# Attention with two score banks, joint maxima of both heads, and another order of start-up loads

## The chip, the cores and the metric

The kernel runs on all 8 cores of one Trainium2 chip. Each core computes 128 of the 1024 tokens and does the shared parts (keys, values, modulations) for itself; the cores don't talk to each other. The metric is the device time of the slowest core in microseconds. PE is TensorE, PEld its weight loads, DVE VectorE, ACT ScalarE, POOL GpSimd, SP SyncE.

## The reference

Two blocks run one after the other on `x` (1024 tokens of 128 channels), a condition vector and a context of 6404 rows. Cut to what matters:

```python
# first block: self attention, cross attention, MLP; 16 heads of 8 channels
m = silu(mod) @ ada_w + ada_b
shift_msa, scale_msa, gate_msa, shift_mlp, scale_mlp, gate_mlp = split(m, 6)
h = layer_norm(x) * (1 + scale_msa) + shift_msa
q, k, v = split(h @ qkv_w + qkv_b, 3)
x = x + (mha(q, k, v) @ self_o_w + self_o_b) * gate_msa
q = layer_norm(x, norm2_g, norm2_b) @ q_w + q_b
k, v = split(context @ kv_w + kv_b, 2)
x = x + mha(q, k, v) @ cross_o_w + cross_o_b
h = layer_norm(x) * (1 + scale_mlp) + shift_mlp
x = x + (gelu(h @ mlp_w1 + mlp_b1) @ mlp_w2 + mlp_b2) * gate_mlp
# second block: x attends once more to the normalised, modulated context
xq, xkv = ada_ln(x, t, Wss_q), ada_ln(context, t, Wss_kv)
q = xq @ Wq + bq
k, v = split(xkv @ Wkv + bkv, 2)
out = x + mha(q, k, v) @ Wp + bp
# mha(q, k, v) = softmax(q k^T / sqrt(8)) v, per head
```

## The kernel before, in words

There are three attentions: `own` (1024 keys), `cross` and `last` (6404 keys each). Heads are worked in 8 pairs, and keys in chunks of 512 and tiles of 128. A head is 8 channels wide. Keys and queries are split into bf16 parts, and all their products stand below each other as 48 rows, with 3 rows more in which the key side is 1 and the query side holds the parts of minus the maximum. So one matmul of 51 rows gives a score with the maximum already taken off. The two heads of a pair stand in partitions 0 to 50 and 64 to 114 of a key buffer (`keys`, four of them, `SLOTS`). The rows of ones are filled once, by `fill` on GpSimd (L432).

**Events.** The maxima are found by another product: 128 queries against 512 keys (L978), reduced on DVE (L755). That is an event, for one head and one chunk, in bank 4 or 5 (`M_BANK`). The first pair takes two chunks at once, in banks 0 to 3. When a pair has all its 26 partial maxima, DVE takes the maximum of both heads (L763) and cuts it into three bf16 parts in four steps that depend on each other (`cut_maxima`, L774 to L781). A "turn" event transposes the parts (L963), and DVE copies them into the queries (L748, L749). `Attention.events` lists the events: a pair's turn stands behind the first `BEHIND` events of the next pair.

**Batches.** A batch is up to four key tiles of one pair: 8 score matmuls (L994) that alternate between the heads, into two of banks 0 to 3 (`S_BANK`, by turns), one exponential of 1024 columns on ACT (L565), and 4 fp32 matmuls that sum the values (L1010, 8 records in the trace) into bank 6. `own` has 2 batches per pair, the others 13. PE's program for batch g is: one event, scores of g+1, further events, work beside the attention, sum of values of g. `events_upto` says how many events may be done by g: the maxima run `OWN_AHEAD` = 5 or `AHEAD` = 8 events ahead of need. In `cross` and `last` this look-ahead is built up one event per batch. Each event waits until DVE has reduced the one before the last.

**Work beside.** During `own` the last 6 of the 13 cross key chunks are projected (keys L919, values L929), during `cross` the last 11 chunks of `last`: row statistics (L662) and normalisation (L684) on DVE, transposes (L901) and projections on PE, evacuation on ACT (L505, L514, L522, L534), splitting on GpSimd (L465 to L469). One such chunk takes 8 batches (`STEP`). Split keys stand in `kp`, four buffers (`STORES`). They are stored to DRAM, by GpSimd's queue (L477) for cross, and SP loads them into the key buffers (L371, six transfers per pair).

**Start-up.** SP loads the small columns, the tokens, 15 of 30 weight blocks, the core's own tokens, bias rows, the placing matrix (fp32, into `probs`) and the context. DVE does statistics, then normalises 8 tiles, then the core's own tokens, then all four modulations and the gates (L858 to L864). ACT turns the placing matrix into bf16 (L603). PE makes the modulations (L1085 to L1088), transposes, projects own keys, own queries and values, then the first `EARLY` = 7 chunks of cross, which DVE splits (L720 to L722). Only then does `own` begin.

```python
            chunks = [("chunk", p, list(range(c, min(c + wide, self.chunks))), half)
                      for c in range(0, self.chunks, wide) for half in range(2)] if p < PAIRS else []
...
        ahead = min(self.extra, g + 1) if self.ramp else self.extra
        return min(len(self.events), self.turn_at[0] + 1 + ahead - (-(g + 1) * per_pair // self.per_pair))
```

## Time and profile before

| | |
|---|---|
| timed runs | 528.58, 533.36, 535.14 us; median 533.36 |
| profiled execution | 526.22 us, span 524.4 us on its slowest core (core 3) |
| spans of the eight cores | 518.5 to 524.4 us |
| mean granted clock of the cores | 0.861 to 0.880 |
| busy on core 3 | PE 439.1, DVE 389.0, ACT 304.6, POOL 97.2 us |

Busy times overlap, and PE's count its pipelined matmuls. A granted clock of 1 is 2.4 GHz. A group of rows gives the start of an item or a window, its length or busy time, and then the line of the kernel. All rows are of core 3.

### The profile page before, as it was taken

What the parts mean: (1) busy time and instruction counts of PE and PEld (TensorE: products, weight loads), DVE (VectorE), ACT (ScalarE), POOL (GpSimd) and SP (SyncE); (2) the same over time, 40 slices, a digit from 0 to 9 for tenths busy, and PEclk for the clock granted to TensorE, in tenths of its full rate; (3) what the DMA queues carried; (4) which work ended last, traced back from release to release, by engine and by line L of the source; (5) the groups of instructions that cost most, each with busy time, mean ns of one, the idle gap of its engine ahead of it and who ended that gap; (6) DMA issues with size and microseconds to landing.
All of it is one profiled execution on the core that took longest, in us unless ns stands there. A gap on an engine that the chain in (4) does not pass through costs nothing.

```text
span 524.4 us, 11137 instructions; the slowest of 8 cores (518.5 to 524.4 us)
## 1 busy us (share of the span) xinstructions
PE 439.1 (84%) x4526; PEld 205.3 (39%) x4526; DVE 389.0 (74%) x904; ACT 304.6 (58%) x381; POOL 97.2 (19%) x119
## 2 busy tenths in 40 slices
PE   1396599838889999999999988466999999999975
PEld 1374144313333444444444443321234444444432
DVE  4956879546877989899999850358769999999910
ACT  1375167612334767686777778221337677677685
POOL 5702055421300323122222221000000000000000
PEclk9998589866755999999999999655559999999999
DMA  7839425974100618636311003993006525600000
GB/s 232 274 89 161 132 59 130 177 167 104 60 1 20 101 48 145 122 75 121 77 52 42 31 31 65 138 142 49 2 1 95 79 43 71 96 3 1 1 2 6
DMA packets 16443, 42.57 MB, mean 81 GB/s; under 512 B 3668, under 2 KB 9816, under 8 KB 14728
## 3 DMA queue, kind: packets, MB, share of 16 engines
q1 hardware_dynamic: 14984, 36.94, 35.7%
q0 software_dynamic: 1408, 4.92, 3.8%
q8 instruction: 36, 0.59, 0.5%
q14 instruction: 15, 0.12, 0.1%
HBM read 31.16 MB, written 10.69 MB: 80 GB/s over the span
## 4 chain that ended last, share of the span: by engine, by line
PE 56%; DVE 28%; DMA 6%; issue 4%; ACT 4%; SPq 1%; POOL 0%; POOLq 0%; ACTq 0%; DVEq 0%
PE ps L1010 19%; DVE max_part L755 18%; PE ps L978 16%; PE ps L994 9%; PE ps L919 5%; DMA cross_k_parts<-kp 4%; DVE xh L684 4%; PE ps L929 3%; ACT probs L565 2%; DMA x<-in_x_own 2%; PE ps L901 1%; PE ps L1021 1%; DVE max_parts L774 1%; PE ps L950 1%; DVE max_parts L781 1%
## 5 line engine op out<-in xcount | busy, mean ns | idle before, releaser
L755 DVE TENSOR_REDUCE max_part<-ps 128x1 f32<-128x512 f32 (+2 forms) x422 | 280.2, 698 | 45.3 <-PE ps L978 41.8
L565 ACT ACTIVATE probs<-ps 128x1024 f32<-128x1024 f32 (+1 forms) x224 | 224.4, 1009 | 119.2 <-PE ps L994 116.6
L978 PE MATMUL ps<-keys,cross_queries 51*128 51x512 bf16 (+1 forms) x208 | 80.0, 422 | 11.8 <-DVE max_part L755 7.4
L978 PE MATMUL ps<-keys,last_queries 51*128 51x512 bf16 (+1 forms) x208 | 83.0, 438 | 7.5 <-DVE max_part L755 6.6
L1010 PE MATMUL ps<-probs,last_values 128*17 128x256 f32 x816 | 69.4, 408 | 2.2 <-ACT probs L565 1.5
L1010 PE MATMUL ps<-probs,cross_values 128*17 128x256 f32 x816 | 69.6, 408 | 1.6 <-ACT probs L565 1.5
L994 PE MATMUL ps<-last_queries,keys 51*128 51x128 bf16 x816 | 61.4, 228 | 0.5 <-DVE last_queries L749 0.5
L994 PE MATMUL ps<-cross_queries,keys 51*128 51x128 bf16 x816 | 61.2, 228 | 0.0
L978 PEld LDWEIGHTS ps<-keys,cross_queries 51*128 51x128 bf16 x208 | 18.6, 95 | 73.2 <-DVE max_part L755 49.8
L994 PEld LDWEIGHTS ps<-last_queries,keys 51*128 51x128 bf16 x816 | 40.6, 98 | 10.1 <-issue 7.6
L994 PEld LDWEIGHTS ps<-cross_queries,keys 51*128 51x128 bf16 x816 | 40.6, 98 | 10.0 <-issue 7.3
L978 PEld LDWEIGHTS ps<-keys,last_queries 51*128 51x128 bf16 x208 | 18.7, 96 | 64.6 <-DVE max_part L755 57.5
L447 POOL TENSOR_TENSOR rstd<-mv,minus_half 128x4 f32<-128x4 f32 (+2 forms) x19 | 17.4, 917 | 126.9 <-DVE mv L675 126.9
L465 POOL TENSOR_TENSOR kr<-kf,kp 128x512 f32<-128x512 f32 (+1 forms) x19 | 21.0, 1104 | 84.2 <-ACT kp L522 84.2
L789 DVE TENSOR_REDUCE num<-ps 128x16 f32<-128x64 f32 x24 | 4.2, 215 | 42.8 <-PE ps L1021 42.8
L684 DVE TENSOR_SCALAR xh<-nat,mv,rstd 128x128 f32<-128x128 f32 (+1 forms) x59 | 34.3, 776 | 0.1
L514 ACT ACTIVATE kf<-ps,cols 128x512 f32<-128x512 f32 (+1 forms) x28 | 18.9, 674 | 17.8 <-PE ps L919 17.6
L1010 PEld LDWEIGHTS ps<-probs,last_values 128*17 128x17 f32 x816 | 14.0, 97 | 24.5 <-issue 17.1
L1010 PEld LDWEIGHTS ps<-probs,cross_values 128*17 128x17 f32 x816 | 14.2, 97 | 23.8 <-issue 14.6
L522 ACT ACTIVATE kp<-ps,cols 128x512 bf16<-128x512 f32 (+1 forms) x28 | 18.7, 668 | 5.6 <-DMA cross_k_parts<-kp 5.6
L469 POOL TENSOR_TENSOR kp<-kr,kp 128x512 bf16<-128x512 f32 (+1 forms) x19 | 21.0, 1108 | 1.5
L978 PE MATMUL ps<-keys,own_queries 51*128 51x512 bf16 x32 | 13.8, 476 | 8.3 <-issue 6.4
(124 smaller groups left out, 409.4 us busy)
## 6 DMA issues: line engine op xcount, KB each, us to landing
keys<-last_k_parts SPq DMA_DIRECT2D x48, 200.1 KB, 8.6
keys<-cross_k_parts SPq DMA_DIRECT2D x24, 200.1 KB, 6.9
cross_k_parts<-kp POOLq DMA_DIRECT2D x12, 384.0 KB, 7.8
last_k_parts<-kp SPq DMA_DIRECT2D x12, 384.0 KB, 3.7
keys<-cross_k_parts SPq DMA_DIRECT2D x24, 160.0 KB, 10.5
nat<-in_ctx SPq DMA_DIRECT2D x12, 256.0 KB, 3.0
w<-in_w SPq DMA_DIRECT2D x2, 960.0 KB, 14.4
keys<-own_k_parts SPq DMA_DIRECT2D x48, 32.0 KB, 2.8
```

What stands on the lines that cost most here:

```text
L447: nc.gpsimd.tensor_tensor(rstd[:, slot, 0:tiles], mv[:, slot, 0:tiles, 1], minus_half[:, 0:tiles], ALU.pow).then_inc(sem("roots"), 1)
L465: nc.gpsimd.tensor_tensor(kr[:, i, r], kf[:, i, r], parts(0), ALU.subtract).then_inc(sem("pool_split"), 1)
L469: nc.gpsimd.tensor_tensor(parts(2), kr[:, i, r], parts(1), ALU.subtract).then_inc(split_done(c)[0], 1)
L514: nc.scalar.activation(kf[:, c.index % 2, 0:c.rows], ps[:, banks(c)[1], 0:c.rows], ACT.Identity, bias=KEYS[c.at.name][1])
L522: nc.scalar.activation(kp[:, c.index % STORES, SLOT_OF[0], 0:c.rows], ps[:, banks(c)[1], 0:c.rows], ACT.Identity, bias=KEYS[c.at.name][1]) ...
L565: nc.scalar.activation(probs[:, g % 2, :, 0:n, :].rearrange("p s t q -> p s (t q)"), src, ACT.Exp, scale=SCALE).then_inc(sem(f"{at.name}_e ...
L684: return nc.vector.tensor_scalar(target, source, mv[0:r, slot, t, 0:1], rstd[0:r, slot, t:t + 1], ALU.subtract, ALU.mult)
L755: nc.vector.tensor_reduce(max_part[:, p % 2, half, k:k + 1], src.rearrange("p b n -> p (b n)"), AX_X, ALU.max).then_inc(sem(f"{at.name}_ma ...
L919: nc.tensor.matmul(ps[:, banks(c)[1], 0:c.rows], KEYS[c.at.name][0], source(c)[:, 0:c.rows], start=True, stop=True).then_inc(sem("keyed"), 1)
L978: last = nc.tensor.matmul(ps[:, bank + k, 0:width], queries[at.name][rows_of(half), p, :], ring[n % SLOTS][rows_of(half), at.ring_at + c0: ...
L994: last = nc.tensor.matmul(ps[:, S_BANK + 2 * (g % 2) + half, n * P:(n + 1) * P], keys[rows_of(half), at.ring_at + t * P:at.ring_at + (t + ...
L1010: last = nc.tensor.matmul(ps[32 * n:32 * n + VW, O_BANK, 0:2 * P], values[at.name][:, t, p, :], probs[:, g % 2, :, n, :], start=(t < TILES ...
```

## The change

- **Scores.** Two banks (0 and 1), one per head. Per batch the scores are two steps, and so are the exponentials (512 columns each). A head's scores of g+1 wait for that head's exponential of g.
- **Maxima.** An event is a chunk of both heads: two matmuls into two neighbouring banks (2 and 3, or 4 and 5) and one reduction of both. The first pair does the same. The matmuls of an event stand between and behind the two halves of a batch's scores where both are due. Look-ahead is 4 such events, 3 for `own`. A turn stands behind 3 events of the next pair, 1 in `own`. The four cuts stand behind the first three events (`CUTS`).
- **Start-up.** The first 7 weight blocks come alone. Modulations but the first, and the gates, are made two cross chunks later, in bank 5. The placing matrix comes as bf16 by four transfers, the rows of ones by eight, so GpSimd's fills and ACT's copies go. The ones and zeros in the value buffers wait for the normalised own tokens. Twelve matmuls on the identity stand ahead of PE's program.
- **Key buffers.** `kp` has six (`STORES`).

```diff
-S_BANK, M_BANK, O_BANK, X_BANK = 0, 4, 6, 7
+S_BANK, M_BANK, O_BANK, X_BANK = 0, 2, 6, 7
-OWN_AHEAD, AHEAD = 5, 8
+OWN_AHEAD, AHEAD = 3, 4
-BEHIND = {"own": 3, "cross": 5, "last": 5}
-STORES = 4
+BEHIND = {"own": 1, "cross": 3, "last": 3}
+CUTS = [[0], [1], [2, 3]]
+STORES = 6
...
-            sp.dma_start(w[:, 0:W_EARLY, :], a["w"][:, 0:W_EARLY, :]).then_inc(sem("w_early_loaded"), 16)
+            sp.dma_start(w[:, 0:W_FIRST, :], a["w"][:, 0:W_FIRST, :]).then_inc(sem("w_first_loaded"), 16)
...
-            for r in ring:
-                fill(r[:, OWN.ring_at:], TWO_ONES, "token_rows")
...
+            pool.wait_ge(sem("own_q_normed"), 1)
             ones_and_zeros(pool, OWN, 4)
             ones_and_zeros(pool, CROSS, 4)
-            for r in ring:
-                fill(r[:, 0:OWN.ring_at], TWO_ONES, "context_rows")
...
-            def exps(at, g):
-                act.wait_ge(sem(f"{at.name}_scored"), g + 1)
-                if g >= 2:
+            def exps(at, g, half):
+                act.wait_ge(sem(f"{at.name}_scored"), 2 * g + half + 1)
+                if g >= 2 and half == 0:
...
-                nc.vector.tensor_reduce(max_part[:, p % 2, half, k:k + 1], src.rearrange("p b n -> p (b n)"), AX_X, ALU.max
+                nc.vector.tensor_reduce(max_part[:, p % 2, :, c], ps[:, bank:bank + 2, 0:at.chunk_width(c)], AX_X, ALU.max
                                         ).then_inc(sem(f"{at.name}_max_free"), 1)
-                at_chunk = 2 * k + half
-                if p >= 2 and at_chunk < 4 and at is not OWN:
-
-                    cut_maxima(at, p - 1, at_chunk)
...
+                if p >= 2 and c < len(CUTS) and at is not OWN:
+                    for j in CUTS[c]:
+                        cut_maxima(at, p - 1, j)
...
-            dve.wait_ge(sem("x_loaded"), 16)
-            token_statistics(TOKEN["own"][0])
+            dve.wait_ge(sem("mods_product"), 1)
+            make_mods(X_BANK, 0, 1)
             for c in chunks["own"]:
                 for t in range(len(c.tiles)):
                     normalise_chunk(c, t)
+            dve.wait_ge(sem("x_loaded"), 16)
+            token_statistics(TOKEN["own"][0])
             token_normalise().then_inc(sem("own_q_normed"), 1)
...
-                if g >= 2:
-
-                    pe.wait_ge(sem(f"{at.name}_exps"), g - 1)
+                if g:
+
+                    pe.wait_ge(sem(f"{at.name}_exps"), 2 * (g - 1) + half + 1)
...
+                    beside = done < at.events_upto(g) and g + 1 < at.batches and at.events[done][0] == "chunk" and (
+                        at.turn_at[(g + 1) // at.per_pair] < done)
+                    if not beside:
+                        events(min(done + 1, at.events_upto(g)))
                     if g + 1 < at.batches:
-                        scores(at, g + 1)
+                        scores(at, g + 1, 0)
+                        if beside:
+                            begin_event(at, done)
+                            half_event(at, done, 1)
+                        scores(at, g + 1, 1)
+                        if beside:
+                            half_event(at, done, 0).then_inc(sem(f"{at.name}_max_scored"), 1)
+                            done += 1
```

PE's order before, in two batches of `cross` behind the ramp (978 the maxima, 994 the scores, 1010 the sums of values, 963 a turn, 901 a chunk's transposes):

```order
L978 MATMUL ps<-keys,cross_queries 128x512
L994 MATMUL ps<-cross_queries,keys 128x128 x8
L978 MATMUL ps<-keys,cross_queries 128x512
L1010 MATMUL ps<-probs,cross_values 17x256 x4
L963 MATMUL ps<-ident,max_parts 3x128 x2
L994 MATMUL ps<-cross_queries,keys 128x128 x6
L901 MATMUL ps<-ident,xh 128x128 x4
L978 MATMUL ps<-keys,cross_queries 128x512
L1010 MATMUL ps<-probs,cross_values 17x256 x4
```

The same turn in the changed kernel, with the batches on both sides (989 the maxima, 1008 the scores, 1023 the sums, 986 the turn, 909 the transposes):

```order
L1008 MATMUL ps<-cross_queries,keys 128x128 x4
L989 MATMUL ps<-keys,cross_queries 128x512
L1008 MATMUL ps<-cross_queries,keys 128x128 x4
L989 MATMUL ps<-keys,cross_queries 128x512
L1023 MATMUL ps<-probs,cross_values 17x256 x4
L986 MATMUL ps<-ident,max_parts 3x128 x2
L1008 MATMUL ps<-cross_queries,keys 128x128 x6
L909 MATMUL ps<-ident,xh 128x128 x4
L1023 MATMUL ps<-probs,cross_values 17x256 x4
L1008 MATMUL ps<-cross_queries,keys 128x128 x4
```

The eight scores of a batch are now two fours with a maximum matmul behind each. The batch with the turn has no maximum any more.

DVE's order around that turn before (755 the reductions, 781 the last of the four cuts, 748 and 749 the copies, 662 row statistics):

```order
L755 TENSOR_REDUCE max_part<-ps 128x1
L781 TENSOR_TENSOR max_parts<-max_rest,max_parts 128x2
L755 TENSOR_REDUCE max_part<-ps 128x1
L662 BN_STATS stats<-nat 128x6
L748 COPY cross_queries<-ps 3x128
L749 COPY cross_queries<-ps 3x128
```

DVE's order there in the changed kernel, where the reduction is 756 and the copies are 751 and 752:

```order
L756 TENSOR_REDUCE max_part<-ps 128x2
L779 CAST max_parts<-max_rest 128x2
L781 TENSOR_TENSOR max_parts<-max_rest,max_parts 128x2
L665 BN_STATS stats<-nat 128x6
L751 COPY cross_queries<-ps 3x128
L752 COPY cross_queries<-ps 3x128
```

The last two cuts now follow each other behind one reduction, and the copies of the turn come next, with no reduction between.

GpSimd's order in the start-up before, from the fill of the placing matrix on:

```order
L432 MEMSET place 128x1536
L432 MEMSET keys 128x512 x4
L447 TENSOR_TENSOR rstd<-mv,minus_half 128x4 x2
L447 TENSOR_TENSOR rstd<-mv,minus_half 128x1
L326 MEMSET own_values 128x64
L321 MEMSET cross_values 128x136
L323 MEMSET cross_values 4x8
L326 MEMSET cross_values 128x400
L432 MEMSET keys 128x2752 x4
```

In the changed kernel the eight fills of `keys` are gone from that list, and a wait for the normalised own tokens stands ahead of `own_values`. SP's queue in the changed kernel has, in their place, the eight transfers of ones:

```order
L333 DMA w<-in_w 128x896
L334 DMA x<-in_x_own 128x128
L338 DMA last_values<-in_ctx_t 128x1024
L345 DMA place<-in_place 32x384 x4
L338 DMA last_values<-in_ctx_t 128x1536
L348 DMA w<-in_w 128x1024
L349 DMA wide<-in_rows 128x768
L352 DMA keys<-in_ones 3x3264 x8
L338 DMA last_values<-in_ctx_t 128x2048
L338 DMA last_values<-in_ctx_t 128x1796
L393 DMA w<-in_w 128x1920
L367 DMA own_k_parts<-kp 128x3x512 x2
```

The second piece of the weights stands behind five of the thirteen context chunks, and the own-key stores are still behind all constants.

## Rows read from the trace of the kernel before

**Rows 1.** The page: engine shares; granted clock in 40 slices of the span.
```profile
PE 439.1 (84%) x4526; PEld 205.3 (39%) x4526; DVE 389.0 (74%) x904; ACT 304.6 (58%) x381; POOL 97.2 (19%) x119
...
PEclk9998589866755999999999999655559999999999
```

**Rows 2.** Busy time by window: length, then busy (instructions), clock, DMA share, GB/s.
```profile
11.91:23.78 11.87, 4.68 (x21) 4.28 (x21) 11.87 (x9) 3.36 (x4) 11.07 (x9) 1.00 0.97 327
365.80:388.80 23.00, 20.58 (x149) 6.76 (x144) 16.05 (x25) 8.65 (x9) 0.00 (x0) 0.50 0.00 1
392.00:500.00 108.00, 105.36 (x1385) 47.31 (x1377) 99.76 (x209) 79.45 (x84) 0.00 (x0) 0.99 0.32 47
```

**Rows 3.** The chain of waits up to 120 us: start, length, what.
```profile
12.00 11.86 DVE xh L684 x8
...
25.71 3.78 PE ps L919 x4
...
42.24 9.86 DMA cross_k_parts<-kp
...
54.72 2.27 DVE max_part L755 x2
...
117.44 1.88 DMA keys<-cross_k_parts
```

**Rows 4.** Timeline of all engines: inputs, first weights, and normalisations at 115.63.
```profile
7.27 0.87 DVE L662 BATCH_NORM_STATS2 stats<-nat 128x6 f32<-128x128 f32 x4 [2.86 <-DMA nat<-in_x_all]
...
11.13 0.56 PE L1085 MATMUL ps<-silu,w 128*128 128x1 f32 x2 [11.13 <-DMA w<-in_w]
...
115.63 2.14 DVE L684 TENSOR_SCALAR xh<-nat,mv,rstd 128x128 f32<-128x128 f32 x8
```

**Rows 5.** Timeline of DVE, 45 to 55 us: idle time ahead in brackets.
```profile
48.86 0.69 DVE L720 TENSOR_TENSOR kr<-kf,kp 128x512 f32<-128x512 f32 x1 [2.88 <-ACT kp L522]
...
52.84 0.69 DVE L720 TENSOR_TENSOR kr<-kf,kp 128x512 f32<-128x512 f32 x1 [2.11 <-ACT kp L522]
```

**Rows 6.** Timeline of PE, one batch behind the ramp of last.
```profile
389.78 1.05 PE L1010 MATMUL ps<-probs,last_values 128*17 128x256 f32 x8
...
391.17 0.63 PE L978 MATMUL ps<-keys,last_queries 51*128 51x512 bf16 x1
391.27 0.53 PE L994 MATMUL ps<-last_queries,keys 51*128 51x128 bf16 x3
391.73 1.06 PE L1010 MATMUL ps<-probs,last_values 128*17 128x256 f32 x8
```

**Rows 7.** Windows of the sums of values alone (L1010): PE, PEld, clock, DMA, GB/s.
```profile
145.58:151.40 5.82, 2.11 (x16) 0.30 (x16) 0.50 0.00 0
194.36:295.22 100.86, 35.05 (x438) 7.39 (x438) 1.00 0.40 82
413.69:485.63 71.94, 32.55 (x408) 6.88 (x408) 1.00 0.35 51
```

**Rows 8.** The chain of waits in last, steady part and tail.
```profile
398.41 0.56 PE ps L1010 x8
...
413.69 1.90 DVE max_part L755 x3
...
508.42 0.35 PE ps L994 x8
...
510.49 0.35 PE ps L994 x8
```

**Rows 9.** An exponential by form (mean ns); reductions of the first pair, DVE's timeline.
```profile
L565 ACT ACTIVATE probs<-ps 128x1024 f32<-128x1024 f32 x208 | 211.4, 1024 | 115.4 <-PE ps L994 113.2
...
352.39 9.74 DVE L755 TENSOR_REDUCE max_part<-ps 128x1 f32<-128x1024 f32 x9 [1.13 <-PE ps L978]
```

**Rows 10.** Timeline of ACT, two instructions of 512 columns that follow each other.
```profile
38.48 0.69 ACT L514 ACTIVATE kf<-ps,cols 128x512 f32<-128x512 f32 x1
39.07 0.68 ACT L522 ACTIVATE kp<-ps,cols 128x512 bf16<-128x512 f32 x1
```

More of the change, by code:

```diff
@@ L741, in event @@
             def event(at, e):
-                what, p, chunks, half = at.events[e]
-                bank, n = at.maximum_bank(e)
+                what, p, c = at.events[e]
+                bank = M_BANK + 2 * (e % 2)
                 dve.wait_ge(sem(f"{at.name}_max_scored"), e + 1)
@@ L1160 @@
     shared = {
[L1161 removed]
+        "x_all": x.reshape(-1, P, P).transpose(1, 0, 2), "w": w, "cols": cols, "rows": rows, "place": place, "ones": ones, "ctx_t": context.T,
         "ctx": context[:whole].reshape(-1, P, P).transpose(1, 0, 2), "ctx_rest": context[whole:],
```

194 lines of the change are left out of this document (105 added, 89 removed).

## The prediction

> **What bounds the kernel now.** I read the page's engine shares first, then busy time and granted clock by stage, then the chain of waits, and last the order of the instructions in single batches. A batch is four key tiles of one head pair: scores, exponentials, sums of values.
>
> The page shows TensorE (PE) 84% busy and VectorE (DVE) 74% [rows 1]. An average says little here, because the stages differ [rows 2]. The clock row of the page has two long stretches of fives, in each case around the first score batches of cross and of last, and the window of the second (365.8 to 388.8) has a granted clock of 0.50, which is the 1.2 GHz level. In the steady part of the last attention (392 to 500) the clock is 0.99, PE is 98% busy and DVE 92%.
>
> The first maximum of attention is reduced at 54.72 [rows 3]. The chain up to it has two stalls. Eight normalisations take 11.86 us, and GpSimd is busy for 11.07 us of that window, most of it filling key buffers [rows 2, 3]. At 115.63, with no GpSimd work beside them, eight of the same form take 2.14 us [rows 4]. Later, 9.86 us of the chain are the store of an earlier key chunk: there are four key buffers, and ScalarE waits for a free one [rows 3]. On DVE that shows as waits of 2.88 and 2.11 us ahead of the last two splits [rows 5].
>
> In the half-clock stretches a batch takes 2.91 us: the window from 145.58 to 151.40 holds two batches (sums of values are eight records each) [rows 7]. Each such batch has three maximum events, since the kernel is building up its look-ahead of eight. Each reduction must wait for a matmul, and each matmul for a reduction two events back. Once the look-ahead is built, a batch takes 1.95 us at the same clock (389.78 to 391.73) [rows 6], and the clock is at its upper level (0.99) in the window from 392 on [rows 2].
>
> The other windows of that view each run from one point of the pattern to the same point later. In the last attention four pairs, 52 batches of 8 records with a few missing, take 71.94 us: 17.98 per pair, 1.38 per batch. In cross, seven rounds of eight batches, one key chunk projected in each, take 100.86: 14.41 per round, 1.80 per batch [rows 7].
>
> **Start-up: -15 us.** The key-buffer fills leave GpSimd, so I take 2.14 us for the eight normalisations, 9.7 less. They also no longer stand behind the load of the core's own tokens. The first weights are now 448 KB of the 960. The inputs were there at 7.27, all 960 KB of weights at 11.13 [rows 4], so 448 KB should be there at about 9.1. Two matmuls, the scale and shift, 2.14 us and the first h_t put the key projection at 13.5 instead of 25.71 [rows 3]: -12. The buffer waits go too, 2.88 + 2.11 less some 0.2 each that PE's pace needs: -4.6 [rows 5]. The other modulations, gates and base move in between the splits: about 1.4 us of DVE. Sum -15.2. What hides the new transfers (eight loads of ones, four of the placing matrix) is that the constants stay nearly the same in sum. They fill the DMA engines (0.97 share from 11.9 to 23.8) [rows 2], but own keys are needed in the ring only at 39. If that cover fails, because the own-key stores queue behind the constants on SyncE's queue, I lose up to 10. If the split work is covered as well, I gain 2 more.
>
> **Own attention and the change to cross: +1 us (-5 to +5).** One batch more lies between a pair's maxima and their use, which removes waits for the four-step splitting of a maximum. But exponentials of the next batch now stand behind key work that ScalarE awaits, and the score banks are no longer double. The end of this stage is set by key loads rather than engines: the first cross maximum waits for a key load at 117.4 [rows 3]. So a gain inside it would mostly be given back.
>
> **The ramps: -7 and -8 us.** The look-ahead is now four chunks of both heads instead of eight of one, so four batches have an extra event instead of eight. An extra-event batch costs DVE two reductions of 1024 elements. Nine reductions of a stretch that holds eight such and a short one took 9.74 us [rows 9], so I take 1.15 each, 2.3 us, with PE near 2.4 at half clock. Eight batches then cost 4 x 2.4 + 4 x 1.95 = 17.4 against 8 x 2.91 = 23.3: -5.9. Full PE work begins some 10 us after the first score instead of 23, and before, the clock rose within some 6 us of that point (the last 2.91 us batch ends near 387, the window from 392 on has 0.99). Three or four batches more run at the high level, 0.6 us less each: -2. Cross has row statistics in its ramp, so I take one less there. Bounds: 0 if the clock rises no sooner and PE waits as now, -13 each if it rises within the ramp.
>
> **Steady batches: -5.5 us in last, -2 in cross.** DVE gains little: three reductions of 512 in a row take 1.90 us [rows 8], some 0.60 apart, so a pair of them is 1.20 against 1.15 for one of 1024. PE's order changes more. Now a maximum matmul runs, then eight scores alternating between the heads, then the other maximum. In the change the four scores of one head, the other head's maximum, four scores of the other head, the first head's maximum. Rows 6 show that the heads' instructions run beside each other even out of order: at 391.17 a maximum starts before three of the scores that stand ahead of it in the program. So per head the columns stay 1024 and total PE time need not grow. What does grow is a ring. A head has one score bank, so its next scores wait for its exponentials, and sums of values for both. No exponential of 512 columns is in the trace. Half of the 1.024 us for 1024 [rows 9] bounds it from below, ScalarE's other 512-column instructions with 0.68 and 0.69 [rows 10] from above; I take 0.60, and 0.50 from one to the next when they follow closely, since kp starts at 39.07, 0.1 before kf ends [rows 10]. The ring over two batches: sums 0.56, scores 0.35 [rows 8], one exponential to the next 0.50, exponential 0.60, scores 0.35, and waits 0.08: 2.44, so 1.22 per batch. Add one wait per pair. The turn of the maxima now stands right behind the third chunk, whose reduction (1.1) and two splitting steps (0.35) it needs, with sums (0.56) as cover: 1.2 us. A pair: 13 x 1.22 + 1.2 = 17.1 against 17.98, with some 6 pairs: -5.5. Cross: 8 x 1.22 + 3.4 of projections and transposes + 0.7 of turn = 13.9 against 14.41. Its uneven load will eat part of it: -0.2 x 11 = -2. Bounds: a ring of 1.10 would give -14 in last (15.5 a pair, near what DVE's own work takes) and -11 in cross, where DVE's work then bounds it; one of 1.35 gives 18.75 and 14.9, +5 and +5.
>
> The Trainium skill, TensorE: Matmul & The Clock Gate, Part 3, The mechanism, says that matmuls start and end in strict program order, and that a weight load overlaps a running matmul only in another row group. Rows 6 speak against the strict start order. By that rule the sum would be the slower rival below.
>
> **Tails: +2.5 us each.** Behind the last maximum, both stages run sums, scores and exponentials alone: 2.07 us for two batches (508.42 to 510.49) [rows 8]. The ring above makes that 2.3 to 2.4 over some 17 batches: +2.5. If it packs, 0.
>
> **Sum.** -15 + 1 - 7 - 8 - 2 - 5.5 + 2.5 + 2.5 = -31.5. The profiled execution took 526.2 (span 524.4), so 494.7. The timed runs have a median of 533.4, 7 above it, which gives 502. I forecast 498, from the middle of the two (529.8), and price the rivals from there too.
>
> **Rivals.**
> - *The maximum stalls vanish.* Two events of buffering are now 2.3 us of DVE work instead of 1.2, so DVE never starves and the clock rises within the ramp. For it: DVE is 92% busy already in rows 2, and the rest is gaps. Against: the turn wait. Start -15, ramps -11 each, steady -12 and -10, tails +1 each: -57, 473.
> - *The ring eats the gain.* At 1.30 to 1.35 per batch the steady stages give +1 to +5 each and the tails +4.5 to +5.5 each; start and ramps still give -15 and -15, own +1: -18 to -8, near 517. For it: exponentials of both heads are now in one ring with the scores, and each projection on PE delays the whole ring. Against: ScalarE is only 74% busy in the steady part [rows 2].
> - *Slower: the heads do not pack.* If each group of scores waits in line for the maximum ahead of it, PE needs 0.35 + 0.21 + 0.35 + 0.21 + 0.56 = 1.68 per batch (512 columns at 2.4 GHz are 0.21). A pair in last takes 23.0 instead of 17.98 (+30), eight batches of cross 17.5 instead of 14.41 (+34), the ramps turn to +5 each, tails +2.5 each; with the start -15 and own +1 it is +65: 595. The balance turns against the change from about 1.40 per batch. Against: rows 6.
> - *The start does not move*, as own-key stores stand behind the constants: -21.5, 508.
>
> **How the numbers follow.** Forecast 0.55 (486 to 508), vanishing stalls 0.17, ring 0.18, start 0.06, slower 0.04. The range 478 to 518 holds the forecast, most of the ring case, the start case and the near part of the first rival. About 2% can be told from no change, so faster means under 522.7: the far end of the ring case reaches it, and I leave 0.06 of that case to no change. Faster 0.90, same 0.06, slower 0.04.
>
> **What would show it.** Right: first own maximum near 39.5; normalisations 2.1 us; no wait for a store ahead of the last splits; 2.3 to 2.5 us per batch in four ramp batches; the clock up some 10 us sooner after the first score; 17.1 us per pair in last; tails 1.2 per batch. Wrong: half clock throughout a stage, DVE idle over 15% in the steady part, or maxima matmuls never beside scores.

## The result and the profile after

The changed kernel takes 543.3 us in the median of four runs (540.4 to 545.6), the kernel before 532.4 in four runs beside them. The ratio is 1.022 (95% interval 1.017 to 1.026). In some executions, whatever the kernel, the cores of one die show a lower clock and the time is some per cent longer; all medians and ratios here leave these out. The prediction said 498, in a range that ended at 518, so its sign is wrong too. The profiled execution took 545.6 us (span 543.8), 19.4 us more span than the one of before, where the medians differ by 10.9; each difference of two profiles below carries several us of such scatter, and the slowest core is another one from profile to profile.

The page of the changed kernel, shares and clock, as [rows 1]:

```profile
PE 427.8 (79%) x4550; PEld 214.7 (39%) x4550; DVE 358.4 (66%) x707; ACT 321.1 (59%) x601; POOL 86.1 (16%) x111
...
PEclk8886588765769796999999999955699999979999
```

Work fell on PE and DVE, and both are less busy. The stretches of fives are shorter, but sevens and sixes stand between the nines, also in the second half of the span, where before had nines only.

The weight loads of the sums of values, one row per attention: count, min/median/max in ns, then the first and the last start. First the changed kernel:

```profile
L1023 PEld LDWEIGHTS ps<-probs,own_values x128: 92/103/156, 66.5 to 122.6; 128*17 128x17 f32 x128
...
L1023 PEld LDWEIGHTS ps<-probs,cross_values x816: 92/96/122, 159.6 to 345.6; 128*17 128x17 f32 x164
...
L1023 PEld LDWEIGHTS ps<-probs,last_values x816: 92/96/121, 386.0 to 537.3; 128*17 128x17 f32 x164
```

Then the same of the kernel before:

```profile
L1010 PEld LDWEIGHTS ps<-probs,own_values x128: 92/96/154, 65.9 to 105.6; 128*17 128x17 f32 x128
...
L1010 PEld LDWEIGHTS ps<-probs,cross_values x816: 92/96/122, 142.7 to 326.8; 128*17 128x17 f32 x164
...
L1010 PEld LDWEIGHTS ps<-probs,last_values x816: 92/96/121, 367.6 to 517.9; 128*17 128x17 f32 x164
```

These cut the difference into parts. Up to the first sum of own it is +0.6 instead of the -15 forecast. Own takes 56.1 us instead of 39.7: +16.4. The way to cross is -0.1, cross 186.0 for 184.1 (+1.9), the way to last -0.4, last 151.3 for 150.3 (+1.0), and the end is the same 6.5. The sum is +19.4. The medians over all eight cores say the same of the stages: own 55.1 for 37.9, cross 184.6 for 184.1, last 150.6 for 150.2. So three things need a cause: the start gained nothing, own lost 16, and cross and last, with 22.5 us of forecast gain and 5 of forecast loss in ramps, steady parts and tails, stood still.

**Start.** The chain of waits of the changed kernel, up to its first steady maximum, as [rows 3]:

```profile
9.48 1.04 DVE xh L687 x4
...
12.70 2.00 PE ps L927 x2
...
19.71 24.12 DMA own_k_parts<-kp
...
49.05 9.03 DMA keys<-own_k_parts
```

The engine part comes as forecast: four normalisations in 1.04 us (forecast 2.14 for eight), key projection at 12.70 (forecast 13.5). Then a store of 384 KB takes 24.12 us and lands at 43.8. In the kernel before, the same stores were issued some 13 us later, took 2.6 us in the median, and had landed by 33.3 to 35.6 on all cores. So the keys of own were ready in DRAM some 8 us later than before, not sooner. From 10 to 25 us the DMA engines were near full in both kernels, but moved 236 to 308 GB/s on the eight cores, against 293 to 320 before. Behind that store on SyncE stand the key loads, and the one on the chain takes 9.03. The issues list has a median of 24.5 us to landing for the two own-key stores. ScalarE waits for the same store, since the seventh key chunk reuses its buffer (total, times, longest, us):

```profile
ACT kp L531 <- DMA own_k_parts<-kp: 11.6, 1, 11.6
```

**Own.** Timelines of ScalarE and of PE in the middle of the changed kernel's own attention:

```profile
92.99 0.69 ACT L523 ACTIVATE kf<-ps,cols 128x512 f32<-128x512 f32 x1 [4.53 <-PE ps L927]
93.58 0.68 ACT L531 ACTIVATE kp<-ps,cols 128x512 bf16<-128x512 f32 x1
94.15 0.60 ACT L573 ACTIVATE probs<-ps 128x512 f32<-128x512 f32 x1
```

```profile
94.80 0.61 PE L1008 MATMUL ps<-own_queries,keys 51*128 51x128 bf16 x4 [0.76 <-ACT probs L573]
```

ScalarE sits 4.53 us at the evacuation of a key projection (the projection itself starts 1.54 us late, behind DVE's L792), though scores for its next exponential are there. PE's next scores wait for that exponential, because a head has one bank. The granted clock of this stage is 0.77 (66.5 to 122.6), against 0.92 before (65.9 to 105.6), so part of the 16 us is PE at the lower clock.

**Ramp of last.** Sums of values on PE's timeline, as [rows 6]:

```profile
386.05 1.06 PE L1023 MATMUL ps<-probs,last_values 128*17 128x256 f32 x8
388.44 0.84 PE L1023 MATMUL ps<-probs,last_values 128*17 128x256 f32 x8
390.89 0.63 PE L1023 MATMUL ps<-probs,last_values 128*17 128x256 f32 x8
393.15 0.63 PE L1023 MATMUL ps<-probs,last_values 128*17 128x256 f32 x8
...
401.90 0.63 PE L1023 MATMUL ps<-probs,last_values 128*17 128x256 f32 x8
```

A batch with an extra event takes 2.39, 2.45 and 2.26 us, and the 0.63 at 390.89 (1.05 at half clock, [rows 6]) shows the clock up within 5 us of the first sum. The tenth batch behind the first is at 401.90, 15.9 us after it. Before, the same ten took 25.9 (367.64 to 393.51). So the ramp gave its 8 and more, and something else in last took it back. The ramp of cross did the same: ten batches in 16.5 us (159.58 to 176.09) for 25.7 (142.66 to 168.40).

**Steady part of last.** Busy time by window, for four pairs from turn to turn, then single stretches around the next turn, as [rows 2]:

```profile
403.68:478.95 75.27, 65.76 (x936) 30.89 (x937) 63.88 (x86) 57.55 (x108) 0.00 (x0) 1.00 0.49 67
478.00:479.00 1.00, 0.05 (x2) 0.08 (x2) 0.77 (x3) 0.04 (x1) 0.00 (x0) 1.00 0.00 0
...
481.00:482.00 1.00, 1.00 (x11) 0.34 (x5) 1.00 (x1) 0.59 (x3) 0.00 (x0) 0.55 0.06 16
482.00:483.00 1.00, 0.58 (x9) 0.45 (x7) 0.10 (x1) 0.90 (x2) 0.00 (x0) 0.50 0.00 0
486.00:488.00 2.00, 2.00 (x26) 0.85 (x18) 1.26 (x2) 1.12 (x3) 0.00 (x0) 0.52 0.00 0
488.00:490.00 2.00, 1.95 (x32) 1.00 (x28) 1.87 (x2) 1.48 (x4) 0.00 (x0) 1.00 0.00 0
```

Four pairs take 75.27 us, 18.8 each, against 17.98 before [rows 7] and 17.1 forecast. At the turn PE is busy for 0.05 us of one, and from 481 to some 488, behind these four pairs, the clock is at 0.50, its 1.2 GHz level, though PE has work again. Waits in the same four pairs:

```profile
PE ps L986 <- DVE max_parts L781: 4.8, 4, 1.2
PE ps L1008 <- ACT probs L573: 2.6, 4, 0.7
...
DVE max_part L756 <- PE ps L989: 8.6, 12, 1.2
```

The turn waits 1.2 us per pair, as forecast. PE also waits once per pair for an exponential (0.7), and DVE, which had 4.3 us of waits for a maximum matmul in four pairs before, now has 8.6. DVE is idle for 15% of this window (63.88 busy of 75.27), one of the prediction's signs of being wrong.

### The profile page after: what moved, and what is told of

Its sections match the earlier page's. It is cut to its first block, busy times and chain, and to the rows that moved or that the text cites. A ratio compares the mean times of both kernels' runs of the same rounds, so it can differ in the third digit from the quotient of the medians.

```text
span 543.8 us, 11216 instructions; the slowest of 8 cores (535.3 to 543.8 us)
## 1 busy us (share of the span) xinstructions
PE 427.8 (79%) x4550; PEld 214.7 (39%) x4550; DVE 358.4 (66%) x707; ACT 321.1 (59%) x601; POOL 86.1 (16%) x111
## 3 DMA queue, kind: packets, MB, share of 16 engines
q1 hardware_dynamic: 15224, 37.06, 37.9%
## 4 chain that ended last, share of the span: by engine, by line
PE 44%; DVE 25%; ACT 15%; DMA 7%; issue 6%; SPq 1%; POOL 0%; POOLq 0%; ACTq 0%; DVEq 0%
DVE max_part L756 17%; PE ps L1008 14%; ACT probs L573 12%; PE ps L1023 12%; PE ps L989 5%; DMA own_k_parts<-kp 4%; PE ps L927 4%; PE ps L937 4%; DVE xh L687 2%; PE ps L909 2%; DMA keys<-own_k_parts 2%; ACT kp L531 1%; PE ps L1034 1%; DVE stats L665 1%; DMA nat<-in_x_all 1%
## 5 line engine op out<-in xcount | busy, mean ns | idle before, releaser
L756 DVE TENSOR_REDUCE max_part<-ps 128x2 f32<-128x1024 f32 (+1 forms) x224 | 258.7, 1182 | 67.8 <-PE ps L989 65.9
L573 ACT ACTIVATE probs<-ps 128x512 f32<-128x512 f32 (+1 forms) x448 | 243.4, 589 | 96.8 <-PE ps L1008 94.2
L1008 PE MATMUL ps<-last_queries,keys 51*128 51x128 bf16 x816 | 73.3, 226 | 7.9 <-ACT probs L573 4.9
L1008 PE MATMUL ps<-cross_queries,keys 51*128 51x128 bf16 x816 | 72.6, 227 | 8.2 <-ACT probs L573 4.6
L989 PE MATMUL ps<-keys,last_queries 51*128 51x512 bf16 (+1 forms) x208 | 67.0, 424 | 8.2 <-DVE max_part L756 7.7
L1008 PEld LDWEIGHTS ps<-cross_queries,keys 51*128 51x128 bf16 x816 | 45.5, 98 | 62.5 <-ACT probs L573 43.8
L1008 PEld LDWEIGHTS ps<-last_queries,keys 51*128 51x128 bf16 x816 | 45.9, 97 | 61.5 <-ACT probs L573 51.4
L989 PE MATMUL ps<-keys,cross_queries 51*128 51x512 bf16 (+1 forms) x208 | 66.0, 419 | 4.5 <-DVE max_part L756 3.7
L523 ACT ACTIVATE kf<-ps,cols 128x512 f32<-128x512 f32 (+1 forms) x28 | 18.8, 672 | 25.5 <-PE ps L927 25.4
L986 PE MATMUL ps<-ident,max_parts 128*3 128x128 bf16 x48 | 5.7, 232 | 29.4 <-DVE max_parts L781 29.4
L531 ACT ACTIVATE kp<-ps,cols 128x512 bf16<-128x512 f32 (+1 forms) x28 | 18.8, 671 | 11.6 <-DMA own_k_parts<-kp 11.6
L927 PE MATMUL ps<-last_values,w 128*128 128x512 f32 (+1 forms) x26 | 16.0, 699 | 12.1 <-ACT kp L531 10.6
L687 DVE TENSOR_SCALAR xh<-nat,mv,rstd 128x128 f32<-128x128 f32 (+1 forms) x59 | 22.6, 406 | 0.1
```

What stands on the lines that cost most here:

```text
L523: nc.scalar.activation(kf[:, c.index % 2, 0:c.rows], ps[:, banks(c)[1], 0:c.rows], ACT.Identity, bias=KEYS[c.at.name][1])
L531: nc.scalar.activation(kp[:, c.index % STORES, SLOT_OF[0], 0:c.rows], ps[:, banks(c)[1], 0:c.rows], ACT.Identity, bias=KEYS[c.at.name][1]) ...
L573: nc.scalar.activation(probs[:, g % 2, half, 0:n, :].rearrange("p t q -> p (t q)"), ps[:, S_BANK + half, 0:n * P], ACT.Exp, scale=SCALE).t ...
L687: return nc.vector.tensor_scalar(target, source, mv[0:r, slot, t, 0:1], rstd[0:r, slot, t:t + 1], ALU.subtract, ALU.mult)
L756: nc.vector.tensor_reduce(max_part[:, p % 2, :, c], ps[:, bank:bank + 2, 0:at.chunk_width(c)], AX_X, ALU.max).then_inc(sem(f"{at.name}_max ...
L927: nc.tensor.matmul(ps[:, banks(c)[1], 0:c.rows], KEYS[c.at.name][0], source(c)[:, 0:c.rows], start=True, stop=True).then_inc(sem("keyed"), 1)
```

## The experiments

Ratios are to the kernel before, with their 95% intervals; its median beside the runs was 528.4 to 531.0. Edits are to the changed kernel unless it is said.

**e1_spread, e2_order: the own-key store.**

```diff
-                    sp.dma_start(r[HALF * half:HALF * half + PARTS, :].bitcast(F32), a["ones"]).then_inc(sem("ones_loaded"), 16)
...
             pool.wait_ge(sem("own_q_normed"), 1)
+            for r in ring:
+                for half in range(2):
+                    pool.dma_start(r[HALF * half:HALF * half + PARTS, :].bitcast(F32), a["ones"]).then_inc(sem("ones_loaded"), 16)
```

> The changed kernel with its eight transfers of ones issued by GpSimd's queue behind the normalised own tokens instead of SyncE's. Theory A: a transfer of 3 rows of 13,056 bytes is served by only three of the 16 DMA engines, eight of them hold these three for some 9 us (24 packets of about 1 us each), and everything behind them on SyncE's queue, the own-key stores above all, waits for the slowest engine. Then the own-key store lands near 35 us instead of 43.9, ScalarE's wait for a key buffer falls from 11.6 us to under 4, and the time falls by 6 to 9 us, to 534 to 537. Rival B: the store waits for the plain mass of constants ahead of it (6.4 MB), whoever carries the ones. Then it lands at 41 or later and the time stays within 2 us of the changed kernel's 543.

539.2 us, 1.014 (1.009 to 1.020). ScalarE's wait fell to 8.2 us and the median landing to 20.8: a miss for both theories' numbers, in between them. e2_order has this too, and the stores go first:

```diff
+            for c in chunks["own"]:
+                store_keys(c)
+            load_ctx_t(3)
             sp.dma_start(w[:, W_EARLY:, :], a["w"][:, W_EARLY:, :]).then_inc(sem("w_loaded"), 16)
-            for c in chunks["own"]:
-                store_keys(c)
```

> As the run before, and the own-key stores are issued ahead of the last context piece and the last 15 weight blocks. Theory A with B as a second part: landing near 29 us, first own maximum near 43 instead of 50.6, 4 to 6 us less than the run before, near 530. Rival: the DMA engines are full anyway, and what is moved behind the stores holds back the cross stores and the first key loads in turn: less than 2 us below the run before.

539.4 us, 1.017 (1.011 to 1.022), no gain over the run before, as the rival said. Yet the stores land after 9.9 us, and ScalarE's wait is gone. The first own maximum is at 38.7 to 45.3 us on the eight cores (46.9 to 50.6 in the changed kernel, 49.2 to 54.8 before). Own is as long as it was (56.1 us on the slowest core). Over the eight cores the median span fell from 532.4 to 529.7 us, but the slowest core stayed (537.5 for 537.4), at a clock of 0.83 in this profile. So the early start reaches most cores and not the slowest. On the chains of most cores a key load now takes 10 to 12 us; e9_loads looks at them.

**e3_start, e4_att: the kernel before, with one half of the change each.** The edits are the pieces of the change's own diff, by its list: start-up and key buffers, or scores and maxima:

```diff
-STORES = 4
+STORES = 6
...
-S_BANK, M_BANK, O_BANK, X_BANK = 0, 4, 6, 7
+S_BANK, M_BANK, O_BANK, X_BANK = 0, 2, 6, 7
-OWN_AHEAD, AHEAD = 5, 8
+OWN_AHEAD, AHEAD = 3, 4
```

> The kernel before with the start-up part and the six key buffers of the change alone (the transfers of ones as in the change); scores, maxima and look-ahead as before. Theory: the start is worth 0 to 5 us, since the own-key store lands as late as in the changed kernel; the loss is all in the attention part: 528 to 532. Rival C: GpSimd's and the transfers' changes cost something further on too, and it is as slow as the changed kernel, 540 or more.

528.5 us, 0.998 (0.995 to 1.002): the start-up part was worth nothing, and cost nothing.

> The kernel before with the attention part of the change alone (two score banks, joint maxima, look-ahead 4 and 3, turns behind 3 events and 1); start-up and four key buffers as before. Theory: the stages lose what the two traces show (own +14, cross +4, last +3, ramps and transition -5): 545 to 549. Rival D: the own stage is slow only because of the late key loads and the low clock that the new start brings; then its own stage takes about 53 us as before and the time is 532 to 536.

544.5 us, 1.028 (1.021 to 1.034). The whole loss is the attention part. Own takes 55.2 us (66.4 to 121.6) with the old start, so rival D is out. The low clock is there with the old start too (0.81 in own), so it comes with the attention part.

**e5_shift, e6_turn, e7_both, e8_own2: what in the attention part.** The first two are edits to e2_order; e7_both has both of them, and e8_own2 is an edit to e7_both.

```diff
-                    for what, c, _ in BESIDE[at.name][g - (at is CROSS)] if g else BESIDE[at.name][0]:
+                    for what, c, _ in BESIDE[at.name][g - (at is not LAST)] if g else []:
```

> As e2_order, and ScalarE does the work beside the own attention one batch later, behind the exponentials of the next batch (as it does in cross). Theory E: with one score bank per head the next scores wait for exponentials that stand behind a projection's evacuation on ScalarE, and this stretches own from some 40 us (first to last sum of values, before) to 56. Then own takes 45 or less and the time is 10 us or more below e2_order's 539, under 530. Rival F: the turn of the maxima, two chunks and a chain of four cuts per pair, sets the pace of own; then its 56 us stay within 2, and so does the time.

530.3 us, 1.002 (0.997 to 1.006), 9 us or 1.5% under e2_order. Own takes 46.2 us instead of 56.1, at a granted clock of 0.90 (0.77 in the changed kernel), and its waits changed so; first the changed kernel, then e5_shift, each over its own attention:

```profile
ACT kf L523 <- PE ps L927: 13.0, 6, 4.5
ACT cross_values L543 <- PE ps L937: 12.6, 5, 3.9
...
PE ps L1008 <- ACT probs L573: 8.2, 16, 1.1
```

```profile
ACT kf L523 <- PE ps L927: 3.1, 5, 1.2
PE ps L1008 <- ACT probs L573: 2.7, 5, 0.7
...
ACT cross_values L543 <- PE ps L937: 0.3, 1, 0.3
```

Rival F alone is out, and theory E holds in its mechanism: 25.6 us of ScalarE's waits for projections became 3.4. Its numbers are narrowly missed, 46.2 against 45 or less and 9 us against 10 or more. How much of the 10 us is the wait and how much the clock that rose with it, no run takes apart.

```diff
-OWN_AHEAD, AHEAD = 3, 4
-BEHIND = {"own": 1, "cross": 3, "last": 3}
+OWN_AHEAD, AHEAD = 3, 5
+BEHIND = {"own": 1, "cross": 4, "last": 4}
```

> As e2_order, but in cross and last a turn stands behind four events of the next pair instead of three, and the look-ahead is five events. Theory G: the turn wait (1.2 us per pair) starves DVE and the ring behind it (gaps of 2.2, 2.2 and 1.8 us between sums of values instead of 1.2) and lets the clock fall now and then; then a pair in last takes 17.3 instead of 18.6 us, cross and last together are 8 to 12 us shorter, 528 to 531 in all. Rival H: the ring of scores and exponentials sets the pair's time wherever the turn stands; a pair stays at 18.3 or more, the time within 3 us of 539.

528.4 us, 0.997 (0.994 to 1.000), 11 us under e2_order. The slowest core of the e2_order profile had the low clock just named, so the stages are compared by the medians of eight cores: cross took 179.9 us for 185.6, last 145.4 for 150.6. That is 11 us, inside the 8 to 12 of theory G. Pairs in last now take 17.5 and 18.1 us by turns, so G's 17.3 was too low.

> Both edits of the two runs before together. If both theories hold, the gains add: 516 to 522. If E alone holds 529, if G alone 529, if neither 539.

519.7 us, 0.981 (0.977 to 0.986): the two add (9 and 11 us alone, 20 together).

```diff
-OWN_AHEAD, AHEAD = 3, 5
-BEHIND = {"own": 1, "cross": 4, "last": 4}
+OWN_AHEAD, AHEAD = 4, 5
+BEHIND = {"own": 2, "cross": 4, "last": 4}
```

> As e7_both, and in own a turn stands behind two events of the next pair instead of one, with look-ahead four instead of three. Theory F gives 4 us or more in own against e7_both; theory E gives less than 2.

517.6 us, 0.975 (0.969 to 0.980). Own takes 41.1 us, against 48.0 in e7_both and 39.7 before (medians of eight cores: 41.2, 47.8 and 37.9). So F was a second cause of the length of own, besides E, and not its rival. The time fell by 2 us only, which the intervals do not tell from nothing.

**e9_loads to e12_ahead4: the start again, and which half of the turn edit.** In e8_own2 the first own maximum lay anywhere from 38.8 to 53.5 us. On the slowest of its cores a store took 12.56 and a key load 15.19:

```profile
20.33 12.56 DMA own_k_parts<-kp
...
35.27 15.19 DMA keys<-own_k_parts
```

```diff
             for p in range(SLOTS):
                 load_pair(OWN, p)
+            load_ctx_t(3)
+            sp.dma_start(w[:, W_EARLY:, :], a["w"][:, W_EARLY:, :]).then_inc(sem("w_loaded"), 16)
...
+                if at is OWN:
+                    pe.wait_ge(sem("w_loaded"), 16)
                 pe.wait_ge(sem(f"{at.name}_heads"), 1)
```

> As e8_own2, and the first four pairs' key loads are issued ahead of the last context piece and the last weight blocks, whose wait on PE moves from the start of own to its end. Theory J: own-key stores (12.6 us) and key loads (15.2 us) share the DMA engines with constants that nobody needs yet, which is why the first own maximum lies at 38 to 54 us from core to core; without that it lies under 42 on all cores, and the time is 4 to 8 us below e8_own2's, 510 to 514. Rival K: the cross stores of GpSimd's queue alone hold the loads back; the spread and the time stay (within 2 us).

511.2 us, 0.968 (0.965 to 0.972). The first own maximum is at 39.0 to 41.4 on all eight cores. Theory J holds: the spread is gone, and the time is 6 us lower, though the two intervals still overlap. The prediction's 39.5 was what the engines can do, if the transfers let them.

> As e8_own2 in the attention part, with start-up and four key buffers of the kernel before. If the start-up part is worth nothing, it stands within 2 us of e8_own2, 516 to 520; if the new start is worth the 3 to 10 us by which the first maximum comes earlier on most cores, 521 to 528.

520.3 us, 0.985 (0.981 to 0.990). By the ratios that is 1.1% above e8_own2, some 6 us for the new start, where its two expectations meet.

> The kernel before with the start-up of e9_loads and six key buffers, and its own attention part. Theory L: what e3_start missed is the early landing of the own keys; here the start is worth 8 to 12 us and the time is 518 to 523. Rival M: a start that is over sooner is given back in own, since its projections and stores set the end of own; then 526 to 530, as e3_start.

518.2 us, 0.978 (0.972 to 0.983). Its first own maximum is at 39.6. Theory L holds: the start-up edits that gave nothing in e3_start give 2.2% once the ones go by GpSimd's queue and stores and first loads stand ahead of what is not yet needed. The attention part with its order mended gives 1.5% by itself (e10_oldstart).

> As e9_loads, with a look-ahead of four events instead of five in cross and last, the turn still behind four events. If the later turn is what helped (theory G), it keeps its gain, and the ramp is one batch shorter: within 3 us of e9_loads. If the longer look-ahead helped, the turn now comes just when it is needed, a pair in last takes 18.3 us or more again, and the time is 7 us or more above e9_loads.

533.2 us, 1.010 (1.007 to 1.013): the rival's side, and 22 us above e9_loads, three times what it asked. e13_behind3 is the other half (e9_loads with a turn behind three events):

> As e9_loads, but a turn stands behind three events of the next pair, with the look-ahead of five. e12_ahead4 showed that a turn behind four events with a look-ahead of four is no help (533). If slack behind the turn is all that counts (theory N), two events of slack give as much as e9_loads or more: 509 to 513, a pair in last at 17.7. If the turn also needs a reduction between its last cuts and itself (theory G in full), it waits 1.2 us per pair as in the changed kernel: a pair at 18.3 or more, 517 to 522.

527.9 us, 0.998 (0.993 to 1.002). By the ratios that is some 15 us above e9_loads, more than either theory gave. Medians of eight cores, in e9_loads, e12_ahead4 and e13_behind3: cross 180.8, 193.1 and 185.0 us, last 145.2, 154.9 and 156.0. Four pairs of last, from turn to turn, in e9_loads, in e12_ahead4 and in e13_behind3 (here core 5), each followed by PE's longest wait there (for e9_loads also DVE's):

```profile
392.28:463.40 71.12, 66.22 (x936) 31.33 (x937) 62.96 (x87) 57.54 (x109) 0.00 (x0) 1.00 0.37 54
...
DVE max_part L756 <- PE ps L989: 7.5, 12, 0.8
PE ps L1008 <- ACT probs L573: 3.2, 8, 0.7
```

```profile
388.30:468.47 80.17, 72.21 (x940) 32.72 (x937) 63.94 (x87) 57.35 (x109) 0.00 (x0) 0.89 0.42 63
...
PE ps L1008 <- DVE last_queries L752: 4.7, 4, 1.2
```

```profile
395.74:474.29 78.55, 69.30 (x936) 31.38 (x937) 63.56 (x86) 57.84 (x108) 0.00 (x0) 0.96 0.32 49
...
PE ps L986 <- DVE max_parts L781: 4.6, 4, 1.2
```

With the turn right behind the last cuts, it waits 1.2 us for them. With the turn right ahead of its use, the next scores wait 1.2 us for DVE's copies (L752), which stand behind a whole reduction. The four pairs are 9 and 7 us longer than in e9_loads, twice the 4.7 and 4.6 us of the waits. The clock (0.89 and 0.96) goes with the rest. One pair of e12_ahead4 and two pairs of e13_behind3 ran at 1.00:

```profile
407.76:426.80 19.04, 16.78 (x240) 7.82 (x237) 16.00 (x24) 14.41 (x28) 0.00 (x0) 1.00 0.42 66
```

```profile
436.28:474.29 38.01, 33.19 (x468) 15.27 (x469) 31.70 (x43) 28.92 (x54) 0.00 (x0) 1.00 0.23 34
```

That is 19.0 per pair in both, against 17.8 in e9_loads: at the upper level a turn wait of 1.2 us costs 1.2 us. The changed kernel fits, with its 75.27 against 71.12 and four waits that sum to 4.8. Both distances are needed: theory N is out, and G holds with e12's half added.

**e14_twice, e15_wide: bytes or engines.** The changed kernel, with 16 transfers of 24 KB more behind the ones. Three rows each in e14_twice (first piece), 48 in e15_wide (second piece); ScalarE waits for them ahead of own:

```diff
+            for i in range(4 * SLOTS):
+                sp.dma_start(probs[PARTS * i:PARTS * (i + 1), :, :, :, :].rearrange("p b s t q -> p (b s t q)"),
+                             a["ones"][:, 0:4 * TILES * P]).then_inc(sem("spare_loaded"), 16)
...
-                sp.dma_start(probs[PARTS * i:PARTS * (i + 1), :, :, :, :].rearrange("p b s t q -> p (b s t q)"),
-                             a["ones"][:, 0:4 * TILES * P]).then_inc(sem("spare_loaded"), 16)
+                sp.dma_start(probs[0:PARTS * 4 * SLOTS, :, :, :, :].rearrange("p b s t q -> p (b s t) q")[:, i, :],
+                             a["w"][0:PARTS * 4 * SLOTS, i, :]).then_inc(sem("spare_loaded"), 16)
```

> The changed kernel, and behind the transfers of ones 16 more of three rows of 8,192 bytes each, which are never read (392 KB, 48 packets), on SyncE's queue. Theory A (only three of the 16 DMA engines serve such a transfer, and whatever is behind waits for them): the own-key store lands 8 to 12 us later than in the changed kernel, 52 to 56 us. Rival B (it is the mass of bytes): 2 us later, near 46.

> The changed kernel with the same number of extra transfers and the same bytes in the same place as e14_twice, but each over 48 rows (512 bytes each). Theories A and B both: the own-key store lands some 2 us later than in the changed kernel, near 46; only what 16 further issues on SyncE's queue cost could add to that, and that e14_twice has as well.

547.6 and 542.3 us (ratios 1.036 and 1.027, two executions each). The last own-key store on the chain of the slowest core, in e14_twice and in e15_wide:

```profile
19.73 27.48 DMA own_k_parts<-kp
```

```profile
23.03 20.55 DMA own_k_parts<-kp
```

It lands at 47.2 and at 43.6; the changed kernel has 43.8. Over the eight cores the medians to landing are 24.4 to 28.3 us, and 20.7 to 24.1 (changed kernel 20.7 to 24.5). So 392 KB over 48 rows cost nothing there, and the same bytes by three rows 3 to 4 us. That is theory A in direction, at under half of its size; the packets differ too (8,192 and 512 bytes), and these two runs do not tell rows from packet size. I estimate from it that the ones of the change itself (306 KB) account for some 3 of the 24 us; e1_spread, without them, found 20.8 for 24.5. Most of the rest is the constants that stood ahead of the stores, since e2_order moved the last two of them behind and found 9.9. The Trainium skill (DMA: Bandwidth & Descriptors, Why a DMA increments its semaphore by 16 and not by 1) says that the number of engines of a transfer is the largest, up to 16, that divides the slowest dimension of both its sides. That makes three for three rows. By that rule e14_twice had to be the slower one, and the landing times (47.2 against 43.6) agree.

**e16_sums: the rest of a pair.** e9_loads has no turn wait, and a pair still takes 17.8 us. ScalarE's and PE's timelines there:

```profile
394.92 0.38 ACT L579 ACTIVATE sums<-ps 128x256 f32<-128x256 f32 x1 [0.21 <-PE ps L1023]
```

```profile
395.84 0.23 PE L1008 MATMUL ps<-last_queries,keys 51*128 51x128 bf16 x1 [0.65 <-ACT probs L573]
```

```diff
                     exps(at, g, 0)
-                    if g and g % at.per_pair == 0:
-                        sums_out(at, g // at.per_pair - 1)
                     exps(at, g, 1)
+                    if g and g % at.per_pair == 0:
+                        sums_out(at, g // at.per_pair - 1)
```

> As e9_loads, and at a change of pairs ScalarE copies the sums of the pair behind both exponentials of the next pair's first batch, not between them. Theory O: the rest of what the prediction missed per pair in last (17.8 us in e9_loads against 17.1) is this copy, which waits for the sums and so holds back the second head's exponential and, with one score bank per head, the next scores (0.65 us of wait once per pair and a gap of 2.15 us between sums of values). Then a pair takes 17.1 to 17.3, and the time is 4 to 9 us lower, 503 to 507. Rival P: the sums of the next pair then wait for the copy instead; the pair stays within 0.2 us.

500.2 us, 0.945 (0.941 to 0.948). Four pairs of last, turn to turn:

```profile
386.96:455.70 68.74, 66.92 (x936) 31.50 (x937) 62.94 (x87) 56.73 (x109) 0.00 (x0) 1.00 0.38 56
```

That is 17.19 per pair; theory O holds, and the time fell by more than it asked. PE's waits for an exponential in four pairs fell from 3.2 to 0.6 us, and DVE's for a maximum matmul from 7.5 to 4.7, near the 4.3 of the kernel before. Sums of values behind one of the turns (x6 is the short last batch of a pair):

```profile
406.40 0.62 PE L1023 MATMUL ps<-probs,last_values 128*17 128x256 f32 x6
408.14 0.63 PE L1023 MATMUL ps<-probs,last_values 128*17 128x256 f32 x8
409.71 0.63 PE L1023 MATMUL ps<-probs,last_values 128*17 128x256 f32 x8
```

The two intervals are 1.74 and 1.57 us; then 1.13 and 1.33 follow by turns. Behind every other turn the second is 2.16 (390.66 to 392.82), with the transposes of finished sums (L1034) in it.

This kernel, the changed one with its orders mended, is 5.5% faster than the kernel before.

## Why the prediction was wrong, by its own steps

- **Start-up, -15: failed as a step, in the overlap that was to hide the transfers.** The engine side came as worked out, the transfers did not. The sum said that nothing is lost since "the constants stay nearly the same in sum", and priced the failing cover at up to 10, with a chance of 0.06 as a rival. Measured, the first maximum moved from 54.64 to 49.45 us (medians of eight cores 53.0 and 49.7), and the first sum not at all. The store is not slow by itself (2.6 us before). It stands behind constants that the earlier engines now overtake (e2_order) and, for some 3 us, behind three-row transfers (e1_spread, e14_twice), and the key loads collide with weights (e9_loads). With all three moved, the first own maximum came within 2 us of the forecast 39.5 on all cores; no run moved stores and loads alone.
- **Own, +1 (-5 to +5): as large a miss, +16.4.** The text names the very mechanism (exponentials behind key work, no double banks) and then puts no price on it, because key loads ended the stage before. But a stage whose slack is used up gets a new end. ScalarE's order was worth 9 to 10 us (e5_shift) and the turn behind one event another 7 of the length of own (e8_own2), each with the clock that it brought back: 0.77 in the changed kernel, 0.90, then 0.94.
- **Ramps, -7 and -8: held.** 2.4 us per extra batch as forecast, the clock up within 5 us of the first sum, ten batches of last 10 us shorter and ten of cross 9.
- **Steady part of last, -5.5: failed by terms that are missing in the sum.** The ring of 1.22 was right: two exponentials take 1.09 us (forecast 0.50 and 0.60, from [rows 9, 10]), and sums of values in last follow each other by 1.13 and 1.33 us by turns. The turn wait of 1.2 was right too, and cost what it lasts. But 13 x 1.22 + 1.2 is a pair with nothing else in it, and the measured one has 18.8. One missing term is the copy of the sums between two exponentials: 0.6 per pair (e16_sums: 71.12 to 68.74 in four pairs). It also brought the second wait for an exponential and DVE's waits, since e9_loads has these without a turn wait and e16_sums has not. The other is the start of a pair: e16_sums has neither the turn wait nor the copy in the way, and still takes 17.19, where thirteen batches of 1.22 are 15.9. So 1.3 us per pair stand in the longer batches behind the turn (1.74 and 1.57 or 2.16 instead of 1.23). One of them makes up the maximum that the turn's batch leaves out, with two maxima behind its scores; what else holds them up stays open. That 17.19 is near the forecast 17.1 is therefore luck: the forecast had the turn wait in it, and this rest not. Finally, the stretch at half clock behind the turn at 478.95 is in no term.
- **Cross, -2: not reached.** The stage gained 9 us in its ramp and was still 1.9 us longer, so its steady part and tail lost some 11 instead of the forecast gain of 2 and loss of 2.5. The later turn of e6_turn took some 6 us out of it, and e16_sums stands 4 us below e9_loads in cross (176.4 for 180.8, medians).
- **Tails, +2.5 each: held.** The chain in the changed kernel's tail goes round once in 2.45 us for two batches (525.27 to 527.73 below), against the 2.3 to 2.4 forecast and 2.07 before [rows 8]. Over 17 batches that is +3.2.

```profile
525.27 0.39 PE ps L1008 x4
525.67 0.56 PE ps L1023 x8
...
526.59 1.09 ACT probs L573 x2
...
527.73 0.39 PE ps L1008 x4
```

- **The rivals.** The one that ended slower (heads do not pack) did not happen: PE's batch is 1.23 us, not 1.68. The sum of the first rival (-57) leaves out own's +1; that changes nothing else. The change was slower by a mechanism that none of them had: with one bank per head, instructions that stand between two exponentials on ScalarE became time of PE (the key work of own, the copy of the sums), and own-key stores landed later than before. The way to see it was to write out ScalarE's queue for one batch of own and one change of pairs, as was done for PE and DVE.

## What to carry to other kernels

When a buffer goes from double to single, list every queue that holds its producer and its consumer, and price each instruction that stands between two uses; here the second buffer had hidden them. A hand-over in several steps (here reduce, cut, transpose, copy) needs distance on both sides: work between its last input and itself, and work between itself and its first use. When engines get a faster start, sort the transfers by the time at which each is needed, since those in front now decide.

## What the runs showed of the hardware

- The granted clock fell in the middle of full work, some 2 us behind a short gap. In the changed kernel PE stood still for 1.2 us at the turn near 478.9, and from 481 to 488 the granted clock was 0.50 to 0.55; sums of values there follow by 1.96 us instead of 1.23. Not each gap was followed by that: in the four pairs before, with the same 1.2 us each, the clock stayed at 1.00. In e12_ahead4 the four pairs had clocks of 0.91, 1.00, 0.83 and 0.84 and took 19.5, 19.0, 20.5 and 21.2 us. Whether the gap is the cause, and what tells the turns apart, stays open.
- Equal bytes in the same number of transfers, in three rows of 8,192 bytes or 48 of 512, differ by 3.6 us in when a store behind them lands (4.9 us in the medians of eight cores).
